# Row sums of x on VectorE, late transposes of the own x tiles, and new orders on every engine

## What was changed

Of the 32 row sums of x, 12 go to VectorE (a `tensor_reduce` with add); sums are kept unscaled. GpSimd writes the own normalised tiles as rows into `xnT`, without waiting for TensorE, and adds the mask afterwards. TensorE transposes the tiles later, three PSUM buffers in turn, and ScalarE's copy from PSUM to `xnT` multiplies by the scale of x; VectorE's copies are gone. All 16 quantised tiles use the same form (scale, offset, one fused floor-and-add, one fused floor-and-subtract, both on VectorE); VectorE's separate floors for four tiles and GpSimd's three subtractions are gone. The first x tile arrives as two DMAs, the x units come earlier in the stream, and two ring buffers lie in `wq` instead of `xqT`. The second layer norm's scalars are computed for tiles 0, 1+2, 3+4, 5+6 and 7. The rank DMAs no longer stand behind the first bias addition but wait for the arrival of the factor tile in `ctxo` 0. The first attention product waits for all eight scaled x tiles. The orders of all engines are written anew, now from the first tile on.

```diff
-STREAM = list('xxx' + 'cxx' * 6 + 'cx' + 'c' * 9)
+STREAM = list('xcxxx' + 'cxxx' * 4 + 'c' * 11)
...
+SUM_VECTOR = [2 * u + 1 for u in range(X_UNITS) if u % 4 != 3]
+SUM_SCALAR = [c for c in range(NT) if c not in SUM_VECTOR]
+LN_GROUPS = [[0], [1, 2], [3, 4], [5, 6], [7]]
...
 SCALAR_ORDER = """
...
+    sum.0 dev.0 dev.1 sum.2 dev.2 dev.3 sum.4 dev.4 dev.5 sum.6 dev.6 sum.7 dev.7 rown.0 sum.8 dev.8
+    dev.9 sum.10 dev.10 dev.11 sum.12 dev.12 dev.13 sum.14 sum.15 dev.14 dev.15 sum.16 dev.16 sum.18
+    dev.17 dev.18 dev.19 sum.20 dev.20 sum.22 dev.21 sum.23 dev.22 dev.23 sum.24 dev.24 dev.25 sum.26
+    dev.26 sum.28 dev.27 dev.28 dev.29 sum.30 dev.30 sum.31 dev.31 rall.0 root.0 yx.0 yx.1 offset.x0
+    offset.x1 yx.2 offset.x2 yx.3 yx.4 yc.0 offset.c0 yc.1 yc.2 offset.c1 yc.3 offset.c2 yc.4
+    offset.c3 yx.5 yx.6 offset.c4 yc.5 yx.7 yc.6 offset.c5 yc.7 offset.c6 offset.c7 offset.x3 bound.00
+    offset.x4 square.0 offset.x5 offset.x6 square.1 norm.0 high.0 bound.01 square.2 bound.02 norm.1
+    norm.2 high.1 fhigh.00 fhigh.01 square.3 fhigh.02 square.4 high.2 norm.3 norm.4 offset.x7 high.3
+    square.5 high.4 square.6 norm.5 bound.10 bound.11 norm.6 bound.12 high.5 square.7 high.6 norm.7
+    fhigh.10 fhigh.11 fhigh.12 high.7
 """
 VECTOR_ORDER = """
...
+    sum.1 top.0 sum.3 cabs.0 top.1 sum.5 top.2 top.3 top.4 top.5 cabs.1 top.6 cabs.2 own.0 sum.9
+    cabs.3 top.7 top.8 sum.11 sum.13 top.9 top.10 cabs.4 cabs.5 top.11 top.12 top.13 sum.17 top.14
+    sum.19 top.15 top.16 top.17 top.18 cabs.6 top.19 sum.21 cabs.7 top.20 top.21 sum.25 top.22 top.23
+    cabs.8 top.24 top.25 sum.27 cabs.9 sum.29 top.26 top.27 top.28 top.29 cabs.10 cabs.11 top.30
+    top.31 cabs.12 xtop.0 cabs.13 xmax.0 cabs.14 cabs.15 cabs.16 cabs.17 cabs.18 cabs.19 cabs.20
+    xscale.0 cabs.21 cabs.22 cabs.23 cabs.24 cabs.25 round.x0 cabs.26 cabs.27 less.x0 cabs.28 cabs.29
+    cabs.30 cabs.31 ctop.0 round.x1 cscale.0 less.x1 round.x2 round.c0 less.x2 alpha.0 less.c0
+    round.c1 round.c2 less.c1 round.c3 less.c2 fours.3 round.c4 less.c3 fours.4 less.c4 round.c5
+    round.c6 round.c7 less.c5 twos.3 fours.5 fours.6 less.c6 less.c7 round.x3 round.x4 fours.7 add.0
+    twos.4 add.1 inverse.0 less.x3 twos.5 less.x4 add.2 round.x5 twos.6 twos.7 less.x5 add.3 inverse.1
+    ftop.0 low.0 round.x6 add.4 less.x6 fscale.0 low.1 flow.00 flow.01 flow.02 add.5 inverse.2 low.2
+    result.00 result.01 round.x7 low.3 result.02 less.x7 add.6 low.4 inverse.3 add.7 result.03 ftop.1
+    low.5 result.04 inverse.4 fscale.1 low.6 flow.10 result.05 low.7 flow.11 result.06 flow.12
+    result.07 result.10 result.11 result.12 result.13 result.14 result.15 result.16 result.17
 """
 POOL_ORDER = """
...
+    rank.1 rank.2 bias.0 rank.3 rank.4 bias.1 rank.5 rank.6 bias.2 bias.3 rank.7 bias.4 bias.5 bias.6
     bias.7
 """
 TENSOR_ORDER = """
...
+    turnx.0 spreadx.0 turnx.1 turnx.2 turnx.3 turnx.4 turnx.5 turnx.6 spreadc.0 ranks.0 ranks.1
+    turnx.7 ranks.2 chunk.0 chunk.1 third.0 chunk.2 third.1 third.2 third.3 chunk.3 chunk.4 third.4
+    third.5 third.6 third.7 chunk.5 chunk.6 chunk.7 product.3 turn.0 product.4 product.5 turn.1
+    spread.0 product.6 turn.2 second.00 second.01 turn.3 second.02 turn.4 second.03 product.7 turn.5
+    second.04 spread.1 turn.6 second.05 turn.7 second.06 second.07 second.10 second.11 second.12
+    second.13 second.14 second.15 second.16 second.17
 """
...
-        alias = xqT[:, :, :].rearrange("p t n -> p (t n)").bitcast(F32).rearrange("p (s n) -> p s n", s=RING - ST)
         wq = sb("wq", [P, KT, D], BF16)
+        alias = wq[:, :, :].rearrange("p t n -> p (t n)").bitcast(F32).rearrange("p (s n) -> p s n", s=RING - ST)
...
-                if (w, u) == ('x', OWN_U):
+                if (w, u) == ('x', OWN_U - 1):
...
+            po.wait_ge(ra_own, 1)
+            for t in range(TB):
+                po.tensor_scalar(xnT[:, t, :], xo[:, t, :], ra[:, t:t + 1], ta[:, t:t + 1], ALU.mult, ALU.add) \
+                    .then_inc(xn_done, 1)
+            po.wait_ge(mask_in, 16)
+            for t in range(TB):
                 po.wait_ge(xn_done, t + 1)
                 po.tensor_tensor(xo[:, t, :], xo[:, t, :], maskb, ALU.add).then_inc(masked, 1)
-            po.wait_ge(mask_in, 16)
-            po.wait_ge(ra_own, 1)
-            for t in range(TB):
-                if t >= 2:
-                    po.wait_ge(xnt_done, t - 1)
-                po.tensor_scalar(nbuf[:, t % 2, :], xo[:, t, :], ra[:, t:t + 1], ta[:, t:t + 1], ALU.mult, ALU.add) \
-                    .then_inc(xn_done, 1)
-                if t >= 1:
-                    add_mask(t - 1)
-            add_mask(TB - 1)
-            def quantise(m):
-                po.wait_ge(rounded, m + 1)
-                last_quantised(po, m).then_inc(q_pool, 1)
-            for m in range(Q_EARLY):
-                quantise(m)
...
+                if r == 1:
+                    po.wait_ge(fo_in[0], 16)
...
+                i = SUM_SCALAR.index(c)
                 src, arrival = x_tile(c)
                 act.wait_ge(*arrival)
-                if c >= 2:
-                    act.wait_ge(sum_done, c - 1)
-                act.activation(junk[:, c % 2, :], src, ACT.Copy, scale=-1.0 / D, accum_out=negm[:, c:c + 1]) \
-                    .then_inc(sum_done, 1)
+                if i >= 2:
+                    act.wait_ge(sum_act, i - 1)
+                act.activation(junk[:, i % 2, :], src, ACT.Copy, accum_out=xsum[:, c:c + 1]).then_inc(sum_act, 1)
             def row_dev(c):
-                act.wait_ge(sum_done, c + 1)
+                if c in SUM_VECTOR:
+                    act.wait_ge(sum_dve, SUM_VECTOR.index(c) + 1)
+                else:
+                    act.wait_ge(sum_act, SUM_SCALAR.index(c) + 1)
                 if c >= len(dev_ps):
                     act.wait_ge(max_done, c - len(dev_ps) + 1)
-                act.activation(dev_ps[c % len(dev_ps)][:, :], x_tile(c)[0], ACT.Square, bias=negm[:, c:c + 1],
-                               accum_out=ssq[:, c:c + 1]).then_inc(dev_done, 1)
-            def scale_y(m):
+                act.activation(dev_ps[c % len(dev_ps)][:, :], x_tile(c)[0], ACT.Square, bias=xsum[:, c:c + 1],
+                               scale=-float(D), accum_out=ssq[:, c:c + 1]).then_inc(dev_done, 1)
...
+            def scale_x(t):
+                if t == 0:
+                    act.wait_ge(sx_ready, 1)
+                act.wait_ge(xnt_done, t + 1)
+                act.activation(xnT[:, t, :], turn_ps[t % 3][:, :], ACT.Copy, scale=col(SX)).then_inc(xy_done, 1)
+            def scale_c(k):
+                if k == 0:
+                    act.wait_ge(sw_ready, 1)
+                y = c_tile(k)[0]
+                act.activation(y, y, ACT.Copy, scale=col(SW)).then_inc(cy_done, 1)
+            def offset(m):
                 what, i = QSEQ[m]
-                y, scale = (xnT[:, i, :], SX) if what == 'x' else (c_tile(i)[0], SW)
-                act.activation(y, y, ACT.Copy, scale=col(scale)).then_inc(y_scaled, 1)
-            def offset(m):
-                what, i = QSEQ[m]
+                y, _, d = operands(m)
                 if m >= ND:
                     act.wait_ge(*q_done(m - ND))
-                y, scale = (xnT[:, i, :], col(SXD)) if what == 'x' else (c_tile(i)[0], col(SWD))
-                if QSEQ[m] in Q_SCALED:
-                    act.wait_ge(y_scaled, Q_SCALED.index(QSEQ[m]) + 1)
-                    scale = ULP_AT
-                act.activation(dscr[:, m % ND, :], y, ACT.Abs, scale=scale).then_inc(d_done, 1)
-            for u in range(X_UNITS):
-                for f in (row_sum, row_dev):
-                    for c in range(UNIT * u, UNIT * (u + 1)):
-                        f(c)
-                if u == OWN_U - 1:
-                    act.wait_ge(dev_done, TB)
-                    act.activation(sd[:, 0:TB], ssq[:, 0:TB], ACT.Sqrt, bias=col(EPS), scale=1.0 / D) \
-                        .then_inc(sd_own, 1)
-                if u == X_UNITS - 1:
-                    act.wait_ge(dev_done, NT)
-                    act.activation(sd[:, TB:NT], ssq[:, TB:NT], ACT.Sqrt, bias=col(EPS), scale=1.0 / D) \
-                        .then_inc(sd_all, 1)
-            act.wait_ge(z_ready, 1)
-            act.activation(col(S0), col(Z), ACT.Sqrt).then_inc(root_done, 1)
-            act.wait_ge(xnt_taken, TB)
-            act.wait_ge(masked, TB)
-            act.wait_ge(sx_ready, 1)
-            for m in range(Q_EARLY):
-                offset(m)
-            act.wait_ge(sw_ready, 1)
+                if m == ND - 1:
+                    act.wait_ge(masked, TB)
+                act.wait_ge(xy_done if what == 'x' else cy_done, i + 1)
+                act.activation(d, y, ACT.Abs, scale=ULP_AT).then_inc(d_done, 1)
...
+            def row_sum(c):
+                src, arrival = x_tile(c)
+                dve.wait_ge(*arrival)
+                dve.tensor_reduce(xsum[:, c:c + 1], src, AX_X, ALU.add).then_inc(sum_dve, 1)
...
-            def take_xn(t):
```

(105 more changed lines are left out.)

123 lines of the change are left out of this document (44 added, 79 removed).

## The computation

```python
# x, ctx: (4, 1024, 1024) f32; factors: (8, 1024, 1024); bias: (1024,); mask: (4, 1, 1024)
def fp8_quant_dequant(x):                 # one scale for the whole tensor, all four batches
    scale = 448.0 / max(amax(abs(x)), 1e-12)
    return clip(x * scale, -448, 448).astype(float8_e4m3fn).astype(float32) / scale

n = layernorm(x)                                            # over the last axis, eps 1e-5
x = x + einsum('bmk,bkn->bmn', fp8_quant_dequant(n), fp8_quant_dequant(ctx)) + mask
x = x + einsum('btd,rde->bte', layernorm(x), factors) / sqrt(8) + bias
```

## Baseline

| | |
|---|---|
| time, median of 2 runs | 248.26 us |
| the profiled execution's own time | 248.29 us |
| its span, slowest core (core 1) | 246.2 us |
| spans of the cores | 240.2 to 246.2 us |
| busy PE, DVE, ACT, POOL | 117.8, 186.2, 139.2, 58.5 us |
| mean granted TensorE clock | 0.937 to 0.958 |

### Profiler output for the unedited kernel

One profiled execution on the slowest core, in us unless ns is written; L12 is line 12 of the kernel. 1 busy time (PEld: TensorE's weight loads), 2 busy tenths in 40 slices (PEclk: granted clock), 3 DMA queues, 4 the chain that ended last, 5 costly groups with the idle time before them and its releaser, 6 DMA issues.

```text
span 246.2 us, 2168 instructions; the slowest of 8 cores (240.2 to 246.2 us)
## 1 busy us (share of the span) xinstructions
PE 117.8 (48%) x696; PEld 83.4 (34%) x696; DVE 186.2 (76%) x253; ACT 139.2 (57%) x219; POOL 58.5 (24%) x49
## 2 busy tenths in 40 slices
PE   0000205334400001002613999299566999959995
PEld 0000205224300000002400366244232699948884
DVE  0157598999698689999999999999999873470211
ACT  2799939899789820500797804796277574330000
POOL 1000485778300000030510000233244562000000
PEclk9999999999999999999965799679887999997999
DMA  6999999999999999999994710089999996110111
GB/s 182 266 325 330 320 329 341 335 315 329 317 317 291 307 321 337 335 342 325 325 349 145 277 59 0 0 140 154 156 157 171 174 194 139 45 43 21 45 62 45
DMA packets 10665, 53.33 MB, mean 217 GB/s; under 512 B 1184, under 2 KB 3232, under 8 KB 5536
## 3 DMA queue, kind: packets, MB, share of 16 engines
q1 hardware_dynamic: 8640, 45.88, 57.0%
q0 software_dynamic: 2016, 7.34, 17.5%
HBM read 51.12 MB, written 2.10 MB: 216 GB/s over the span
## 4 chain that ended last, share of the span: by engine, by line
DVE 43%; PE 19%; DMA 19%; SPq 8%; issue 7%; ACT 2%; DVEq 0%; ACTq 0%
PE ps_f L791 17%; DMA stage<-x_rest 13%; DVE cmx L508 9%; DMA stage<-c_rest 6%; SPq L311 4%; DVE xo L628 3%; DVE wq L284 3%; DVE ctxo L549 3%; DVE sqm L513 3%; SPq L305 3%; DVE f_lo L681 3%; DVE xnT L549 2%; DVE xqT L284 2%; DVE dscr L541 2%; DVE xnT L552 2%
## 5 line engine op out<-in xcount | busy, mean ns | idle before, releaser
L702 PE MATMUL ps_t<-ident,nbuf 128*128 128x128 f32 x128 | 24.9, 359 | 57.5 <-POOL nbuf L355 29.4
L791 PE MATMUL ps_f<-f_hi,xnT 128*128 128x256 f16 x256 | 44.5, 278 | 3.0 <-DVE f_lo L681 3.0
L702 PEld LDWEIGHTS ps_t<-ident,nbuf 128*128 128x128 f32 x128 | 20.3, 187 | 62.0 <-issue 56.6
L726 PE MATMUL ps_att<-wq,xqT 128*128 128x512 bf16 x112 | 33.1, 457 | 15.5 <-DVE wq L285 7.7
L513 DVE TENSOR_REDUCE sqm<-ps_att 128x1 f32<-128x1024 f32 x22 | 26.3, 1218 | 15.8 <-ACT ps_att L407 15.8
L791 PE MATMUL ps_f<-f_lo,xnT 128*128 128x256 f16 x128 | 35.7, 279 | 0.0
L791 PEld LDWEIGHTS ps_f<-f_hi,xnT 128*128 128x128 f16 x256 | 25.6, 100 | 6.9 <-issue 3.5
L689 DVE SCALAR_TENSOR_TENSOR xo<-ps_f,sc,xo 128x256 f32<-128x256 f32 x16 | 7.7, 484 | 23.4 <-PE ps_f L791 23.3
L713 PE MATMUL ps_t<-diag,ones 128*128 128x128 f32 x4 | 1.6, 494 | 47.8 <-DVE diag L566 26.7
L726 PEld LDWEIGHTS ps_att<-wq,xqT 128*128 128x128 bf16 x112 | 12.1, 113 | 34.7 <-issue 17.5
L508 DVE TENSOR_REDUCE cmx<-stage 128x1 f32<-128x1024 f32 x16 | 18.6, 1212 | 2.8 <-DMA stage<-c_rest 2.8
(11 more groups left out here) (129 smaller groups left out, 282.4 us busy)
## 6 DMA issues: line engine op xcount, KB each, us to landing
stage<-x_rest SPq DMA_DIRECT2D x8, 1024.0 KB, 25.1
stage<-c_rest SPq DMA_DIRECT2D x8, 1024.0 KB, 14.7
fsum<-fac_ranks POOLq DMA_DIRECT2D x14, 512.0 KB, 6.2
xo<-x_own SPq DMA_DIRECT2D x4, 1024.0 KB, 12.1
ctxo<-c_own SPq DMA_DIRECT2D x4, 1024.0 KB, 27.9
xqT<-x_rest SPq DMA_DIRECT2D x4, 1024.0 KB, 23.3
xqT<-c_rest SPq DMA_DIRECT2D x4, 1024.0 KB, 15.9
stage<-fac SPq DMA_DIRECT2D x4, 1024.0 KB, 18.0
```

Source lines behind the costliest of these rows:

```text
L702: last = pe.transpose(dst[:, k * P:(k + 1) * P], src[:, k * P:(k + 1) * P], ident[:, :])
L726: return pe.matmul(product(t)[0][:, h * H:(h + 1) * H], xqT[:, t, k * P:(k + 1) * P], wq[:, k, h * H:(h + 1) * H], start=(k == 0), stop=(k ...
L791: last = pe.matmul(dst, nT[:, t, s, k * P:(k + 1) * P], ff[:, cb, k, :], start=(k == 0 and i == 0), stop=(k == KT - 1 and i == len(parts) ...
```

## On the chip

New time over old: 0.956, so faster.

The changed kernel takes 239.33 us (median of 11 runs), the kernel before on the same chip 248.94 us (10 runs): a ratio of 0.956, 95% interval 0.952 to 0.960. The forecast was 238 us.

A forecast was written before the change was run, and what follows sets the result against it. Bound by the 32 MB stream and VectorE up to the ctx maximum, then VectorE until the first FFN product, TensorE at the end; 248.3 - 6 - 2 - 2 = 238 us, range 231 to 246.

The forecast's parts named there:

- The ctx maxima end 2 us earlier: First stage up to the ctx maximum: VectorE's maxima end at 112 to 114 us instead of 115.0, 2 us earlier.
- Ctx tile 0 is subtracted at 121 to 122 us: VectorE behind the ctx maximum: this subtraction ends at 121 to 122 us instead of 128.4, 6 us gained on its path.
- The grouped layer norm scalars save 2 us: Second layer norm: computing scalars for grouped tiles saves perhaps 2 us of VectorE's path.
- TensorE waits 5 us ahead of the second half: End of kernel: TensorE waits 215.3 to 220.7 us for the second half's factors; earlier rank loads take off 2 us.
- The second half keeps its 22.8 us: End of kernel: the products on TensorE keep their 22.8 us a half.
- The feared other side: First stage: ScalarE and VectorE wait for each other, stream loses 8 us, first attention product late: 251 us; slower given 0.09.
- the old stream: Up to the ctx maximum: the stream of 32 MB runs at 315 to 340 GB/s.
- One mechanism: VectorE while GpSimd quantised x: two operations stretched to 2.24 and 2.35 us instead of 0.7 and 0.2, 3.7 lost.

## Afterwards

### Why the prediction was right in the total and not in its terms

The change makes the kernel 4.4% faster by the ratio (0.956); the median of all runs is 239.3 us, where 238 were forecast. **The main cause is the new orders of the engines behind the ctx maximum, and the form of rounding, which counts only in them.** The time from the ctx maximum to the last result fell from 127.5 to 118.4 us; the time up to it did not change. With everything that the change does behind the x scale put on the old first stage the kernel took 0.962 of before (0.956 to 0.968), the whole gain within the intervals, and 117.2 us behind the maximum; the same less the form of rounding took 0.978, which is 5.4 us of 246.8; the form of rounding alone, in the old orders, 0.998. The forecast counted five things, and this is what became of them.

- *The ctx maxima end 2 us earlier, with VectorE relieved of copies and ScalarE of row sums.* Wrong in what it brings. The 115.0 us from which it counted are those of the slowest core; the median of the cores was 113.5 us before and is 113.6 us now. VectorE was relieved: before, on six of eight cores it was behind the load when it took the last maxima, and now on seven it waits for the load. But the load then sets the end, landing at 109.2 to 112.2 us, and it landed no earlier than on the two cores where VectorE had waited for it before (108.3 and 109.1 us). Only the x maximum is known earlier, 87.0 us for 91.6. The whole old first stage with the new late part could not be told from the changed kernel, and the changed kernel with all sums back on ScalarE took 0.964; its intervals leave up to 2 us open, of which its trace shows nothing.
- *Ctx tile 0 is subtracted at 121 to 122 us; that takes 6 us out of VectorE's path and out of the time.* The first half is nearly right: 122.4 us, and 4.9 us less behind the maximum. Three floors of 0.7 us and the 3.7 us by which GpSimd had stretched two operations are gone and a rounding of 1.1 us is done later, less two subtractions more (2.3). The step from there to the time failed: alone it gave 0.998. The old order then asked VectorE for four roundings in a row, which waited 3.0 us for ScalarE, and the first attention product was added 33.1 us behind the maximum instead of 33.6. In the new orders the same change takes the kernel from 0.978 to 0.962, 4 us, and 4.9 us by the traces.
- *The grouped layer norm scalars save 2 us.* Wrong: with the scalars tile by tile the changed kernel took 0.952 of before.
- *TensorE waits 5 us ahead of the second half, from 215.3 to 220.7 us; earlier rank loads take 2 of them off.* Reading, size and cause were wrong. In these 5.4 us TensorE ran one more group and waited 2.6 us, on every core; on four of them the lower clock behind the wait cost 1.7 us more. The rank loads alone gave 0.999. The wait was a matter of order: the product that spreads the factors' maximum was written behind two FFN groups and ran 4.3 us after its input was ready. With that chain early in the orders of three engines, and the loads early, the old kernel took 0.988, 3.0 us less, and the interval of 5.4 to 7.0 us between two results became 2.62 on every core.
- *The second half keeps its 22.8 us.* It takes 8 x 2.62 = 21.0. Before, on the slowest core and three others, its first products ran at a granted clock of 0.62 for 4.5 us behind the wait, now at 1.00. The Trainium skill ("TensorE: Matmul & The Clock Gate", Part 1) says that the engine has two clocks, 1.2 and 2.4 GHz, and that standing idle brings the lower one; the 0.62 behind the wait and the 1.00 without it agree. Behind the same wait of 2.6 us the four other cores kept 1.00.
- *Missed altogether: TensorE's wait for the last x tile is filled.* The new orders make the first half's factors ready 16 us earlier (their maximum 51 us behind the ctx maximum, against 67), so four FFN groups can stand ahead of the last attention product. The first group starts 63 us behind the maximum, against 78. Before, TensorE waited 1.3 to 2.1 us for the last tile, tile 7, and its product took 4.9 to 6.1 us; now there is no wait, and it takes 3.6 (for two earlier tiles TensorE of the slowest core still waits 5.4 and 2.9 us). With the last product put back ahead of the groups, the changed kernel took 1.008 of before: TensorE waited 9.2 us for tile 7 and then ran its product in 6.5 us (10.1 to 11.3 and 5.0 to 5.6 us on the other cores).

So the total of 10 us came out through errors that balance. The forecast had 2 us from the maxima (inside the 6) and 2 us from the grouped scalars, where there was nothing; 4 us from the rounding behind the maximum, where there were 4 to 5, but only in the new orders; and 2 us from the wait at the end, where all the late orders together bring 5.4. How these 5.4 us divide was measured only in part: the factor chain of the second half gives 3 of them on the old kernel; the FFN groups moved forward were not tried alone on it, and the 10 to 13 us that they are worth in the changed kernel hold only there, since its other orders put the rounding of tile 7 off. That the total came so near is luck. The feared other side, ScalarE and VectorE holding each other up in the first stage, did not come: from the second slice to 130 us DMA moved 275 to 364 GB/s, and on seven cores the ctx maxima ended with the load. (The forecast gave the old stream as 315 to 340 GB/s; from the fourth slice on its row has 291 to 349. Nothing hangs on it.)

One mechanism was read rightly from two rows. On VectorE a floor of 2.24 us (118.17 to 120.41 us) instead of 0.7 and a product of one column of 2.35 us (121.82 to 124.17) instead of 0.2 each overlapped a GpSimd subtraction and ended 0.6 us behind it and with it; without those subtractions they are gone. GpSimd of the kernel before:

```profile
117.49 2.36 POOL L285 TENSOR_TENSOR xqT<-dscr,xnT 128x1024 bf16<-128x1024 f32 x1 [9.13 <-DVE xnT L552]
121.80 2.35 POOL L285 TENSOR_TENSOR xqT<-dscr,xnT 128x1024 bf16<-128x1024 f32 x1 [1.95 <-DVE xnT L552]
```

The Trainium skill ("SBUF — State Buffer", section "Who interferes with whom") states that a VectorE instruction with two SBUF inputs contends with a GpSimd instruction that reads SBUF, and that the loser blocks until the other has ended. The one-column product, which has two such inputs, agrees: it took as long as the subtraction beside it. The floor has one SBUF input, so this sentence does not bear on it; that it was stretched is what the trace shows.

### What to carry to other kernels

A saving on the busiest engine was worth nothing here (4.9 us of VectorE's path, 0.998) until the orders of the others let its result be used: before counting such a saving, follow the path to the next engine's wait. A gap in a chain of waits is not yet a wait of the engine: look at what it ran in between (here 2.8 of 5.4 us were work). Where an engine waits though its input could have been ready long before, look in its own order for what stands ahead of the missing step; here one small product stood behind two groups, and moving it and its chain forward brought 3 us. And where TensorE's rows show a wait and the lower clock behind it, put work that is ready ahead of the work that waits for the longest chain.

### What the runs showed of the hardware that was not expected

- TensorE's waits cost more than their length. The 16 matmuls of one attention product took 3.6 us without a wait (granted clock 1.00) and 6.5 us at 0.55 behind a wait of 9.2 us, so that wait cost 12 us. In the kernel before, the last product took 4.9 to 6.1 us behind waits of 1.3 to 2.1 us (granted clock 0.73 on core 1).
- The same wait did not cost the same on every core. Behind 2.6 us ahead of the second half, in the kernel before, four cores kept a granted clock of 1.00 and four showed 0.62 for 4.5 us, which cost them 1.7 us. What made the difference was not looked for.
- The rounding of x7 on VectorE took 3.34 us in the changed kernel instead of 1.14, between 185.3 and 188.6 us, while GpSimd added the bias to two tiles (183.3 to 184.6 and 185.7 to 187.6 us). So stretched operations still occur further back, beside GpSimd's bias additions. Their price was not measured.
- The x maximum is known some 4.5 us earlier, but not for the sums on VectorE: with all of them on ScalarE again it was known at 87.7 us, against 87.0 with them and 91.6 before. The new order of the stream is the likely reason; it was not tried alone.
